# Second attention: normalising ahead of the split of the maxima, and two units of scores ahead of the turn of the maxima

## The diff under test

In the second attention (layer 1), TensorE's two first units of scores of batch b+2 come ahead of the turn of the maxima of batch b+1, where they stood behind it. On VectorE the normalisation of batch b-1 comes ahead of the split of the maxima of batch b+2, where it stood behind the split and the second piece. The first attention keeps its order.

```diff
@@ TensorE @@
             for b in STEPS:
+                if layer == 1 and exists(b + 2):
+                    scores(b + 2, 0)
+                    scores(b + 2, 1)
                 if exists(b + 1) and b >= 0:
                     turn_maxima(b + 1)
                 if layer == 1 and b == 2:
                     queries.turn(pe, last, ps_s[1][:, 0, :])
                 if layer == 1 and b == 3:
                     queries.project(pe, last, ps_s[1][:, 0, :])
-                if exists(b + 2):
+                if layer == 0 and exists(b + 2):
                     scores(b + 2, 0)
                     scores(b + 2, 1)
@@ VectorE @@
                     stats(b - 2)
                 if exists(b + 2):
                     maxima(b + 2, 1)
+                if layer == 1 and exists(b - 1):
+                    normalise_output(b - 1)
+                if exists(b + 2):
                     split(b + 2)
                 piece(b, 1)
-                if exists(b - 1):
+                if layer == 0 and exists(b - 1):
                     normalise_output(b - 1)
```

## What the kernel has to compute

```python
def _L1_xattn_ref(query, key, value, mask, Wq, Wk, Wv, Wo):
    ...
    Q = proj(query, Wq, Nq)
    K = proj(key, Wk, Nk)
    V = proj(value, Wv, Nk)
    scores = jnp.einsum('bhqd,bhkd->bhqk', Q, K) / np.sqrt(D_KEY).astype(np.float32)
    scores = jnp.where(mask[:, None, None, :] == 0, NEG_INF, scores)
    if MASK_FUTURE:
        causal = jnp.triu(jnp.ones((Nq, Nk), dtype=jnp.bool_), k=1)
        scores = jnp.where(causal[None, None, :, :], NEG_INF, scores)
    attn = jax.nn.softmax(scores, axis=-1)
    out = jnp.einsum('bhqk,bhkd->bhqd', attn, V)
    out = out.transpose(0, 2, 1, 3).reshape(B, Nq, D_MODEL)
    return out @ Wo
...
    x = x + _L0_xattn_ref(_layernorm(x, axis=-1), ctx_1024, ctx_1024, ...)
    x = x + _L0_ffn_ref(_layernorm(x, axis=-1), ...)
    x = x + _L1_xattn_ref(_layernorm(x, axis=-1), ctx_1024, ctx_1024, mask_BxS2_if1, ...)
    x = x + _L1_ffn_ref(_layernorm(x, axis=-1), ...)
```

## The kernel as it stood

| What | Value |
|---|---|
| time, median of 3 runs | 392.57 us (391.06 to 394.09) |
| the profiled execution: time, span | 393.34 us, 391.6 us |
| its mean granted clock of TensorE | 0.924 |
| TensorE busy | 328.6 us (84%) |
| VectorE busy | 263.7 us (67%) |
| ScalarE busy | 217.9 us (56%) |
| GpSimd busy | 129.5 us (33%) |
| chain that ended last, by engine | TensorE 60%, VectorE 24%, ScalarE 5%, issue 4%, DMA 4% |

### One profiled run, no edit

How to read it: one execution, slowest core, us unless ns; L and a number is a source line. 1 busy time by engine, 2 the same in 40 slices (tenths; PEclk the granted TensorE clock), 3 DMA queues, 4 the chain that set the end, 5 groups by cost and what they waited for, 6 DMA issues and landing times.

```text
span 391.6 us, 9443 instructions
## 1 busy us (share of the span) xinstructions
PE 328.6 (84%) x3290; PEld 243.0 (62%) x3290; DVE 263.7 (67%) x725; ACT 217.9 (56%) x440; POOL 129.5 (33%) x211
## 2 busy tenths in 40 slices
PE   2475699999979999999999999958989887746855
PEld 0343578787743677667777767746777676523533
DVE  6776679898736644663534444297799999567894
ACT  2234367777845755434343345315867677946883
POOL 7526352252560101110010110107567576421341
PEclk9989589999978999999999999976999999966895
DMA  6658875554187603630153010024445440000011
GB/s 195 163 164 189 203 214 154 159 151 128 24 227 128 141 2 67 142 62 2 26 156 106 0 40 0 0 42 116 139 133 162 125 141 6 1 2 7 27 34 42
DMA packets 60283, 37.37 MB, mean 95 GB/s; under 512 B 46780, under 2 KB 54740, under 8 KB 60244
## 3 DMA queue, kind: packets, MB, share of 16 engines
q1 hardware_dynamic: 51732, 34.15, 33.4%
q10 hardware_dynamic: 8512, 2.71, 2.9%
HBM read 24.60 MB, written 9.44 MB: 87 GB/s over the span
## 4 chain that ended last, share of the span: by engine, by line
PE 60%; DVE 24%; ACT 5%; issue 4%; DMA 4%; ACTq 1%; SPq 1%; DVEq 0%
PE ps_h L1594 15%; PE ps_ym L1604 15%; DVE negs L1148 9%; PE ps_vn L1038 5%; PE ps_s L1002 5%; PE ps_e L1020 4%; DMA x_all<-in_x 3%; PE ps_oy L1073 2%; DVE negs L1156 2%; PE ps_oy L1063 2%; PE ps_tf L1996 1%; DVE gu L1857 1%; DVE negs L1159 1%; PE ps_b L1621 1%; DMA q_rows<-q_dram 1%
## 5 line engine op out<-in xcount | busy, mean ns | idle before, releaser
L1148 DVE TENSOR_REDUCE negs<-ps_s 128x8 f32<-128x1024 f32 x64 | 77.5, 1218 | 9.6 <-PE ps_s L1002 9.0
L1507 DVE SCALAR_TENSOR_TENSOR x_all<-ps_ym,c_g,x_all 128x128 f32 (+1 forms) x128 | 36.0, 344 | 63.2 <-PE ps_ym L1604 63.0
L1220 ACT ACTIVATE probs<-ps_e 128x512 f32<-128x512 f32 x128 | 69.7, 595 | 11.8 <-PE ps_e L1020 10.4
L1604 PEld LDWEIGHTS ps_ym<-w,hid 128*128 128x128 f32 x512 | 60.8, 192 | 9.2 <-issue 6.7
L1720 ACT ACTIVATE hid<-ps_h,b 128x512 f32<-128x512 f32 x64 | 43.2, 684 | 35.9 <-PE ps_h L1594 34.4
L1594 PE MATMUL ps_h<-tok_t,w 128*128 (+1 forms) x128 | 62.5, 612 | 0.0
L1604 PE MATMUL ps_ym<-w,hid 128*128 128x128 f32 x512 | 62.2, 276 | 0.0
L1002 PE MATMUL ps_s<-k_rows,q_rows 72*128 72x128 bf16 (+1 forms) x512 | 42.3, 230 | 5.9 <-DVE negs L1148 3.2
L1020 PE MATMUL ps_e<-q_rows,k_rows 76*128 76x128 bf16 x512 | 45.0, 228 | 0.4
L1020 PEld LDWEIGHTS ps_e<-q_rows,k_rows 76*128 76x128 bf16 x512 | 36.0, 102 | 5.1 <-issue 2.2
L1002 PEld LDWEIGHTS ps_s<-k_rows,q_rows 72*128 72x128 bf16 (+1 forms) x512 | 33.7, 103 | 8.2 <-issue 6.8
(11 more groups left out here) (218 smaller groups left out, 543.3 us busy)
## 6 DMA issues: line engine op xcount, KB each, us to landing
k_rows<-k_dram SPq DMA_DIRECT2D x32, 288.0 KB
q_rows<-q_dram SPq DMA_DIRECT2D x32, 288.0 KB
k_dram<-parts SPq DMA_DIRECT2D x35, 128.0 KB, 2.6
q_dram<-parts SPq DMA_DIRECT2D x18, 128.0 KB, 2.2
w<-in_w SPq DMA_DIRECT2D x16, 128.0 KB, 2.7
ctx_t<-in_ctx_t SPq DMA_DIRECT2D x4, 256.0 KB, 7.1
out<-x_all SPq DMA_DIRECT2D x16, 64.0 KB, 1.5
x_all<-in_x ACTq DMA_DIRECT2D x1, 768.0 KB, 10.8
```

What stands on the lines that cost most here:

```text
L1148: dve.tensor_reduce(negs[:, b % 2, pair * PAIR:(pair + 1) * PAIR], ps_s[pair][:].rearrange("p n (h k) -> p (n h) k", h=HQ), AX_X, ALU.max, ...
L1220: act.activation(probs[:, s, q, :], ps_e[:, q % 2, :], ACT.Exp, scale=SCALE).then_inc(exp_done, 1)
L1507: dve.scalar_tensor_tensor(out=batch_of(x_all, g * G + j), in0=ps_y[:, e % 2, j * D:(j + 1) * D], scalar=c_g[:, j, e:e + 1], in1=batch_of( ...
L1604: last = pe.matmul(ps_y[:, e % 2, j * D:(j + 1) * D], hid[:, (e % 2) * M + m, j * P:(j + 1) * P], w2[:, e, m, :], start=(m == 0), stop=(m ...
```

## A guess before measuring

VectorE and TensorE were both taken as nearly full, VectorE's other work deciding which ends a unit. Losses of 3.5 us less 0.5 at the start made 3.0 us over 392.57: 395.5 us, range 393.3 to 397.6.

## Timing with the edit

Change in run time: +1.0%.

| | before | after |
|---|---|---|
| time, median of 6 runs each | 392.88 us (391.06 to 394.09) | 398.22 us (396.35 to 398.75) |
| ratio, 95% interval | | 1.0102 (1.0069 to 1.0135) |
| profiled execution: time, span | 393.34 us, 391.6 us | 398.37 us, 396.6 us |
| TensorE, VectorE busy | 328.6 us, 263.7 us | 331.7 us, 260.8 us |

The kernel became slower by 1.0%. On the 392.57 us from which the prediction started, the ratio gives 396.6 us, 4.0 us more, where 3.0 us more was forecast. The ratio is not the quotient of the two medians, which is 1.0136; the median as it stands, 398.22 us, lies 0.6 us above the range.

What follows compares the result with a forecast made beforehand.

Steps and rivals of the forecast that it cites:

- the ring: Second attention: TensorE's unit to its turn back, normalisation, split, next turn of maxima wait in a circle; about 4.9 us.
- 1.9 us on the light and middling units: Second attention: two light units lose 0.75 us each, three middling ones 0.4 us together.
- 1.1 on the early ones: Start of second attention: three early units without pieces lose 1.6 us together, less 0.5 us saved at the start.
- Units with 4.8 us or more of VectorE work lose nothing: Second attention: units with that much VectorE work were forecast to add nothing to the loss.
- light ones lose 0.75 us: Second attention, two light units: VectorE idles, as its second maxima end 0.9 us ahead of the turn back; 0.75 us each.
- 1.6 us of loss: Second attention, three early units without pieces: forecast to lose 1.6 us together.
- 0.5 us at the start: Start of the second attention: the scores drawn forward save perhaps 0.5 us.
- What freeing the scores gave back: Second attention: scores no longer wait for the split; small gain, VectorE's waits of this kind summing to about 2 us.
- The strongest way to the other side: Second attention: turn back comes early, normalisation finds it done, 2 us of score waits vanish: 391.0 us; no separate chance given.

## Afterwards

### Why the prediction was right in its direction and mechanism, and wrong in where the time is lost

A unit is here TensorE's work from one turn of the maxima to the next. The early units are those up to the turn of batch 7, the late ones those behind it. Before the change a late unit took 4.08 us (light), 4.80 to 4.93 (middling) or 5.00 (heavy), by how much else VectorE had to do in it.

**The main cause.** The change put VectorE's split of the maxima behind its normalisation of the outputs. The normalisation waits for TensorE's turn back, the last work of a unit, and TensorE's next turn of the maxima waits for the split. So each unit of TensorE's work was tied to the next through VectorE. With VectorE's order changed alone, the kernel took 402.02 us against 394.63 before (ratio 1.0169, 1.0100 to 1.0238); with TensorE's order changed alone, 393.62 us (0.9971, 0.9934 to 1.0009). The loss is made by VectorE's order. The scores moved ahead take 0.45 us per unit out of the ring again (4.56 us instead of 5.01), which is why both parts together cost 1.0% and not 1.7%. The intervals of these two ratios overlap; the traces part them, with 71.04 us against 74.75 from the turn of batch 1 to that of batch 15.

**The total came near by luck.** The prediction added 3.0 us, and 4.0 were measured. It had put 1.9 us on the light and middling units and 1.1 on the early ones; in the trace the late units lost nothing and the early ones 4.2 us, so that two misses of opposite sign nearly cancelled. It had given 0.70 to a time within 1% and 0.27 to one slower by more; the ratio, 1.0102, lies just beyond that border, and its interval (1.0069 to 1.0135) covers both sides.

**The ring was right, its length was not.** The prediction said that the split behind the normalisation would close a ring of about 4.9 us, with 3.59 us on TensorE, 0.6 for normalising, 0.6 for the split. TensorE's 3.59 us was exact (302.87 to 306.46). The ring took 4.56 us, because normalisation and split together took 0.88 us (306.49 to 307.37) and not 1.2: 0.50 for the normalisation and 0.38 for the split. The term that missed most is the split: its 0.58 to 0.79 us were read in a kernel where one of its two operations was often stretched beside GpSimd (0.59 us at 305.59, where GpSimd had an operation of 0.63 at 305.52); in the ring each mostly took 0.17 us and they start 0.2 us apart.

**"Units with 4.8 us or more of VectorE work lose nothing", and light ones lose 0.75 us.** This step failed. With both parts from step 5 on only, the kernel took 393.74 us, ratio 0.9985 (0.9950 to 1.0020), and in the changed kernel the late units summed to 37.52 us against 37.69, where the prediction had 1.9 us of loss for the light and middling ones. Light units lost 0.48 us each (4.08 to 4.56). Heavy units won 0.44 (5.00 to 4.56). VectorE before and then after, with GpSimd before in between:

```profile
305.59 0.59 DVE L1156 TENSOR_TENSOR negs<-negs 128x16 f32<-128x16 f32 x1
306.21 0.17 DVE L1159 TENSOR_TENSOR negs<-negs 128x16 f32<-128x16 f32 x1
```

```profile
305.52 0.63 POOL L1300 TENSOR_SCALAR_AFFINE_SELECT probs<-probs 128x512 f32<-128x512 f32 x1
```

```profile
309.83 1.21 DVE L1151 TENSOR_REDUCE negs<-ps_s 128x8 f32<-128x1024 f32 x1
311.06 0.26 DVE L1169 RECIPROCAL inv<-ps_oy 128x16 f32<-128x16 f32 x1
...
311.76 0.17 DVE L1162 TENSOR_TENSOR negs<-negs 128x16 f32<-128x16 f32 x1
```

From the end of one split to the end of the next VectorE does the same work in both orders, one normalisation included. It took 4.99 us before (301.39 to 306.38) and 4.56 after (307.37 to 311.93). Of the 4.99 us, 0.80 went by from the split to the next maxima (301.39 to 302.19: the normalisation, and 0.16 us of waiting for scores), and the next split took 0.79. After, the maxima follow the split at once (at 307.29 us, with its last operation started at 307.19), and normalisation and split took 0.87 together (311.06 to 311.93). That is 0.80 us less, 0.42 of it in the operation that had been stretched to 0.59; 0.38 went back, as the pieces of scaling took 1.29 us where they had taken 0.90. That gain was missing from the sum. The sum of the late units would have fallen further, but one middling unit rose from 4.80 to 5.50 us, where TensorE, now earlier, waited 1.11 us for rows that a DMA had still to write.

**The early units were worth 4 us, not 1.1.** The prediction gave them 1.6 us of loss less 0.5 us at the start. The start was right: 5.69 to 5.10 us in the first distance, 0.6 gained. The four distances after it (2-3 to 5-6) rose from 18.60 to 23.86 us, by 5.3; with the 0.45 us won in 6-7 the balance from the turn of batch 1 to that of batch 7 is 4.2. With both parts below step 5 only, the kernel took 397.34 us, ratio 1.0073 (1.0035 to 1.0111), and 3.0 us more over this stretch. Three things were left out of that term:

- These units had no wait to hide the ring in. Before, TensorE went from turn back to turn without a gap at batches 3 to 6, so normalisation and split come on top in full: from the start of the turn back to the next turn it took 0.23 us at batch 4 before (277.92 to 278.15) and 1.36 after (280.44 to 281.80), less the 0.45 us of scores, which are done in that time. In two of these units the last queries are turned and projected as well, and the scores moved ahead no longer fill ScalarE's copies of them. In the second, TensorE's wait for the copy grew from 0.28 to 0.73 us, which is all of the 0.45 us that the scores moved ahead had saved.
- In one of them the split ran beside GpSimd's subtraction for the queries and took 1.08 us. With that subtraction held until the split was done, the operation took 0.17 us and the unit 6.35 instead of 7.26 us: 0.91 us of the loss came from this meeting alone. In the kernel before, an operation of the same split was stretched too, to 0.44 us beside GpSimd, and cost TensorE nothing: the split ended at 283.02 us, ahead of the turn back at 283.13.
- TensorE's clock was at its lower level, 0.50, in all of 265 to 275 us, where before it was 0.73 on average. That varied between executions of like orders: the unit from the turn of batch 2 to that of batch 3 took 6.65 us in the changed kernel, 5.94 with both parts below step 5 only, and 6.08 with the subtraction held, and all three are the same up to there. About 0.6 to 0.7 us of the profiled 4.2 is such a difference. Why the clock rose when it did was not tried.

The unit of the stretched split, from turn back to turn, on TensorE before and then after (the first row of each is the wait for the queries' copy):

```profile
280.46 0.62 PE L1002 MATMUL ps_s<-k_rows,q_rows 128*128 128x128 bf16 x8 [0.28 <-ACT q_full L293]
...
283.13 0.39 PE L1063 MATMUL ps_oy<-ident,o_t 128*128 128x128 f32 x2
283.36 0.22 PE L1048 MATMUL ps_vn<-identb,negs 128*128 128x128 bf16 x1
```

```profile
284.12 0.62 PE L1002 MATMUL ps_s<-k_rows,q_rows 128*128 128x128 bf16 x8 [0.73 <-ACT q_full L293]
...
286.79 0.39 PE L1063 MATMUL ps_oy<-ident,o_t 128*128 128x128 f32 x2
...
289.06 0.23 PE L1048 MATMUL ps_vn<-identb,negs 128*128 128x128 bf16 x1 [1.43 <-DVE negs L1162]
```

The windows of TensorE from 265 to 275 us, before and then after (columns: length, TensorE's busy time, clock, DMA share, GB/s):

```profile
265.00:275.00 10.00, 8.40 (x104) 0.73 0.44 124
```

```profile
265.00:275.00 10.00, 9.27 (x92) 0.50 0.38 121
```

TensorE was busier and did less, 92 matmuls against 104.

**What freeing the scores gave back** was forecast small, and was: with TensorE's part alone the late units took 36.79 us against 37.69, and the time did not differ from before by more than the interval. TensorE that comes earlier meets the DMAs: in that kernel 0.97 us for rows not loaded yet and 0.95 us for maxima not laid yet, once each. The strongest way to the other side, that TensorE reaches the turn back early enough for the normalisation to find it done, did not happen in light and early units: VectorE waited 0.66 us for the turn back in a light unit and 1.21 us or more in the early ones. In the heavy unit it did happen (no wait ahead of the normalisation at 311.06), and there the unit got shorter.

### What to carry to other kernels

Before moving work A ahead of work B on one engine, follow what A waits for and what B releases: where A waits for the end of another engine's unit and B opens that engine's next one, the move closes a ring, and its length, not the mean of the busy times, sets each unit. Price it unit by unit, and start with the units in which nobody waited before: they pay the ring in full, while units that were long for another reason may get shorter. Operations that go onto such a ring must be looked up in time against GpSimd, since a stretch that cost nothing in a slack place costs its full length there.

### What the runs showed of the hardware

An operation of VectorE with both inputs in SBUF, 16 elements wide, took 0.17 us alone and 1.08 us beside GpSimd's subtraction of 512 elements, started 0.10 us behind it and ended 0.03 us behind it; with the subtraction moved it took 0.17 us again. The reduction of the maxima, which reads PSUM, took 1.21 to 1.23 us in all these units, also where it ran beside nearly all of that subtraction, once that was moved (1.22 us from 286.43, the subtraction 1.16 us from 286.60). The Trainium skill, "SBUF — State Buffer", section "Who interferes with whom", says that an instruction of VectorE with two SBUF inputs contends with one of GpSimd that reads SBUF, and that the later one blocks until the first is through. The trace agrees: 1.08 us beside a subtraction of 1.15.
